# A decoder layer's mixer: the output product in another PSUM bank

### What does this kernel compute?

```python
proj = u @ w_in.T
z, x, B, C, dd_dt, dd_A, trap, angles = split(proj)       # z, x: 256 each, B, C: 128 each
theta = cumsum(tanh(angles) * dt * pi, axis=1)            # sums over the tokens, on TensorE with `upto`
# per head: states decayed by alpha, B and C rotated by theta
y   = ys + D * x
out = y * silu(z)
mix = out @ w_out.T                                       # the output product
x1  = layernorm(u + mix)                                  # the residual sum, then the normalisation
```

### What was edited?

The output product goes to PX1, and its wait for `s_prod` 6 is gone. The token projection of the second sequence of the next group, the next to write PX1, waits for the residual sum. The angle sums take P0 ahead of P1 and wait for the gate product of each bank in turn, and no longer for the residual sum. ScalarE copies the angles in that order too, and the first features wait for their own bank's copy. The last group's first transpose to P0 loses its wait for the residual sum.

```diff
         def angles(act, g):
-            for n, k in enumerate((1, 0)):
-                act.wait_ge(s_theta.sem, s_theta.at(g, n))
-                act.wait_ge(s_frac.sem, s_frac.at(g - 1, 1))
+            for k in range(2):
+                act.wait_ge(s_theta.sem, s_theta.at(g, k))
+                act.wait_ge(s_frac.sem, s_frac.at(g - 1, k))
                 act.activation(ang[:, k, :], (P0, P1)[k][:, :], ACT.Identity, bias=phase[:, 0:1]).then_inc(s_ang.sem, 1)
...
-        def theta(pe, g, output_in_P0=True):
+        def theta(pe, g):
             pe.wait_ge(s_turns.sem, s_turns.at(g, 1))
-            pe.wait_ge(s_prod.sem, s_prod.at(g - 1, 7))
-            for k in (1, 0):
-                if k == 0 and output_in_P0:
-                    pe.wait_ge(s_res.sem, s_res.at(g - 2, 0))
+            for k in range(2):
+                pe.wait_ge(s_prod.sem, s_prod.at(g - 1, 6 + k))
...
-            freed = [(s_ang, 1), (s_ang, 1), (s_prod, 1), (s_prod, 3), (s_prod, 4), (s_prod, 5)]
+            freed = [(s_ang, 0), (s_ang, 1), (s_prod, 1), (s_prod, 3), (s_prod, 4), (s_prod, 5)]
...
-                theta(pe, 0, False)
+                theta(pe, 0)
...
-                    residual_dve(dve, g, P0, xres[par][:, :, :], s_x1, s_res, dve_passed, res, stats, mv)
+                    residual_dve(dve, g, PX1, xres[par][:, :, :], s_x1, s_res, dve_passed, res, stats, mv)
...
                 bank = (PX0, PX1)[b % 2]
                 pe.wait_ge(s_xg.sem, s_xg.at(g, b - 2))
+                if b == 1:
+                    pe.wait_ge(s_res.sem, s_res.at(g - 1, 0))
...
                     pe.wait_ge(s_x1.sem, s_x1.at(0, 3))
-                    pe.wait_ge(s_res.sem, s_res.at(g - 1, 0))
                     transpose_x1(pe, a, t, x1[:, 0:GS, :], P0)
...
                     first_scores(g + 1, 1 - par)
-                    pe.wait_ge(s_prod.sem, s_prod.at(g + 1, 6))
-                    mixer_output(pe, t, g, P0)
+                    mixer_output(pe, t, g, PX1)
```

### What does the profiler show before the change?

The page is one execution under the profiler, slowest core; times in us unless marked ns, Lnnn a source line. Parts: engine busy times, 40 slices in busy tenths (PEclk is TensorE's granted clock), DMA queues, the critical chain, the costliest instruction groups (busy, mean ns, idle before and its releaser), DMA issues. The chain is left out here.

```text
span 625.7 us, 18081 instructions
## 1 busy us (share of the span) xinstructions
PE 570.8 (91%) x6504; PEld 479.7 (77%) x6504; DVE 452.5 (72%) x1134; ACT 279.3 (45%) x548; POOL 223.4 (36%) x287
## 2 busy tenths in 40 slices
PE   6679999999999468999999999688999999999994
PEld 6558888888888356787778778577888888888884
DVE  2856776777777378687778787766887787887863
ACT  2356656665665125565556454434223233233220
POOL 2234336524643674234544556722022022021022
PEclk9989999999999777999999999899999999999998
DMA  7123122212220662544644454000010010110000
GB/s 227 51 80 96 35 69 67 67 50 67 67 67 2 196 177 74 158 122 146 174 131 130 130 153 144 7 2 35 1 35 21 13 34 1 34 34 1 18 18 17
DMA packets 43089, 46.16 MB, mean 74 GB/s; under 512 B 5056, under 2 KB 31328, under 8 KB 43024
## 3 DMA queue, kind: packets, MB, share of 16 engines
q1 hardware_dynamic: 41104, 42.57, 22.9%
q0 software_dynamic: 704, 1.92, 1.1%
q10 hardware_dynamic: 1216, 0.79, 0.5%
HBM read 32.48 MB, written 10.94 MB: 69 GB/s over the span
## 5 line engine op out<-in xcount | busy, mean ns | idle before, releaser
L1982 PE MATMUL bank<-xT_hl_c,w_up 128*128 128x512 f32 x432 | 118.1, 409 | 2.4 <-ACTq L67 2.4
L1903 ACT ACTIVATE sg<-bank 128x512 f32<-128x512 f32 x72 | 42.9, 596 | 105.0 <-PE bank L1982 93.3
L1982 PEld LDWEIGHTS bank<-xT_hl_c,w_up 128*128 128x128 f32 x432 | 76.1, 189 | 15.8 <-ACTq L67 2.6
L1306 DVE TENSOR_REDUCE nmax<-bank 128x4 f32<-128x512 f32 x112 | 72.0, 685 | 22.1 <-PE bank L1463 20.7
L1210 ACT ACTIVATE prob<-bank 128x512 f32<-128x512 f32 x128 | 69.5, 595 | 41.2 <-PE bank L1463 34.3
L1998 PEld LDWEIGHTS bank<-w_down,hid 128*128 128x128 f32 x576 | 74.6, 191 | 5.7
L141 POOL TENSOR_TENSOR rstd<-mv,norm_c 128x4 f32<-128x4 f32 x24 | 5.1, 214 | 199.8 <-DVE mv L135 176.7
L1998 PE MATMUL bank<-w_down,hid 128*128 128x128 f32 x576 | 75.6, 275 | 0.0
L1453 PE MATMUL bank<-neg_i,mask 64*128 64x256 bf16 x512 | 52.4, 284 | 8.3 <-issue 3.0
L1936 DVE TENSOR_TENSOR gu<-sg,bank 128x512 f32<-128x512 f32 x64 | 43.8, 684 | 22.1 <-ACT sg L1903 12.3
L788 POOL TENSOR_TENSOR w_tok<-xg 128x256 f32<-128x256 f32 x32 | 23.8, 743 | 88.2 <-DVE xg L859 62.7
(11 more groups left out here) (222 smaller groups left out, 1164.5 us busy)
## 6 DMA issues: line engine op xcount, KB each, us to landing
rows<-sum_rows_scratch SPq DMA_DIRECT2D x32, 256.0 KB, 3.3
k_stack<-k_scratch SPq DMA_DIRECT2D x32, 128.0 KB, 2.8
q_stack<-q_scratch SPq DMA_DIRECT2D x32, 128.0 KB, 2.8
k_scratch<-k_part SPq DMA_DIRECT2D x16, 192.0 KB, 2.3
q_scratch<-q_part SPq DMA_DIRECT2D x16, 192.0 KB, 2.4
x<-xT_in SPq DMA_DIRECT2D x8, 256.0 KB, 7.6
mask<-mask_in SPq DMA_DIRECT2D x8, 256.0 KB, 3.0
xres<-x_in SPq DMA_DIRECT2D x8, 256.0 KB, 3.6
```

The costliest lines, as they stand in the source:

```text
L1306: dve.tensor_reduce(nmax[:, b, 4 * u:4 * u + 4], (SS0, SS1)[n % 2][:, :].rearrange("p (i k) -> p i k", i=4), AX_X, ALU.max, negate=True).t ...
L1903: act.activation(sg[:, k, :], GG[k][:, :], ACT.Silu).then_inc(a_s.sem, 1)
L1982: mm = pe.matmul(bank[:, :], w_up[:, which, a, c, :], xT_hl[par][:, v, :], start=(n == 0), stop=(n == 2))
```

### What were the times without the change?

| | |
|---|---|
| time, median of 3 runs | 627.01 us (625.69 to 627.44) |
| the profiled execution: its own time, its span | 627.42 us, 625.7 us |
| TensorE matmul (PE) busy | 570.8 us, 91% of the span |
| TensorE weight load (PEld) busy | 479.7 us, 77% |
| VectorE (DVE) busy | 452.5 us, 72% |
| ScalarE (ACT) busy | 279.3 us, 45% |
| GpSimd (POOL) busy | 223.4 us, 36% |
| TensorE busy in 40 equal slices, in tenths | `6679999999999468999999999688999999999994` |
| granted TensorE clock in the same slices, in tenths | `9989999999999777999999999899999999999998` |

### What was expected?

The prediction took TensorE to bound the mixer's groups: about 0.3 us saved in each of six or seven groups makes 1.8 to 2.2 us, of which about 1.9 gets through, giving 625.1 us, range 623.4 to 627.1 us.

### What happened to the run time?

The edit hardly moved the run time (-0.43%).

The changed kernel takes 624.3 us (median of 22 runs, 621.96 to 627.1), the kernel before 627.0 us beside it (22 runs, 624.45 to 631.67). The ratio is 0.9957, with a 95% interval of 0.9942 to 0.9973, so it is faster by 0.27 to 0.58%, about 2.7 us.

What follows compares the result with a forecast made beforehand.

Steps and rivals of the forecast that it cites:

- TensorE bounds the mixer, so its idle time is time of the kernel: In the mixer's steady groups, TensorE was said to be busy without gaps but for 0.30 us ahead of every second output product.
- About 0.3 us per group, 1.8 to 2.2 us in all: In the mixer, removing two TensorE waits was to save about 0.3 us in each of six or seven groups.
- a mean distance of 21.27 us between output products less the 20.96 us between the last two: Mixer groups: three from 107.40 to 171.20 take 21.27 us each, the next 20.96 without such a wait; about 0.3 us gain.
- the angle sums' wait: In the mixer, the angle sums span 2.29 us, their second half waiting for the residual sum, which starts at 109.65.
- the 0.30 us at every second output product: In the mixer, TensorE idles 0.30 us there, waiting for VectorE's first gate product because both use the same bank.
- The token projection's new wait for the residual sum costs nothing: Next group's second token projection, at 112.80, waits for a residual sum ending at 110.34, 2.46 us early, so no cost.
- The way to a slower kernel that was named: Residual sum some 3 us later delays the token projection: 0.6 us in each of seven groups, 4.2 us, 631.2 us.
- The handover to the attention passes most of the gain on: After the mixer TensorE idles 3.63 us for `xT_hl`; that chain moves up with the last group, passing about 1.9 us.
- The gain of about 1.9 us that was forecast: Whole kernel: the part of the mixer's 1.8 to 2.2 us expected to get through, attention and expert stages unchanged.
- a change within 0.3%: Whole kernel's time: chance 0.48 for within 0.3%, against 0.45 for faster and 0.07 for slower by over 0.3%.

### Why was the prediction right, and what it missed?

The main cause of the 2.7 us is that two waits of TensorE went, in each of the mixer's groups: the output product no longer waits for VectorE's first gate product, and the angle sums no longer wait for the residual sum. With both put back, and the first features' wait with them, while the output product stayed in the new bank, the kernel took 1.0002 times the time of the kernel before (0.9985 to 1.0019). The changed kernel takes 0.9957 times (0.9942 to 0.9973). The last of the three waits concerns the preparation ahead of the groups alone. The bank matters through the waits that it forces, and by itself brings nothing that can be measured.

- **TensorE bounds the mixer, so its idle time is time of the kernel.** Right. From the second angle sums to the seventh output product the profiled execution fell from 146.79 to 144.33 us, 2.46 us. With the output product's wait put back alone it was 145.85 us, with the residual sum's alone 145.64, so that they cost 1.52 and 1.31 us.
- **About 0.3 us per group, 1.8 to 2.2 us in all.** Right in kind, too small: the groups gave 2.46 us, and five of the six distances between output products fell by 0.35 to 0.41 us. The term that was mis-sized is the gain per group. It was taken as a mean distance of 21.27 us between output products less the 20.96 us between the last two, which was read as free of waits. Those 20.96 us were not free: the angle sums in them still waited for the residual sum, and their span fell from 2.10 to 1.95 us and the distance to 20.80. On the other side the mean of 21.27 fell to 20.88 only, as a pause of VectorE in one of its three groups stays. The first error made the gain 0.16 us per group too small, the second 0.08 us too large, so some of the closeness is luck. The prediction named the angle sums' wait, and yet called TensorE free of gaps but for the 0.30 us at every second output product. There were more, which print no idle time between matmuls: 0.27 us among the weight loads of every second angle sums, and about 0.10 us ahead of the output products between. In the angle sums of the last group not even the weight loads show idle time, and only their span is longer, 2.02 us against 1.87.
- **The token projection's new wait for the residual sum costs nothing.** Right. After the change TensorE's list of waits holds none for the residual sum. The sum ends at 108.04 and the token projection starts at 110.16, 2.12 us later, where 2.46 us were forecast. The way to a slower kernel that was named, a residual sum some 3 us later, did not come up.
- **The handover to the attention passes most of the gain on.** Right. From the seventh output product to the first value projection it is 24.80 us before and 24.78 after, and 24.48 to 24.94 in the kernels with waits put back. From there to the end all six profiled executions took between 408.27 and 408.90 us.
- **What was left out.** The change also lets the first features start after the copy of their own half of the angles, and the prediction gave no term to that. In the preparation, from the first to the second angle sums, it took 0.67 us off the profiled execution: ScalarE no longer waits for TensorE's second sums at the end. With that wait put back alone this stretch took 19.27 us again, and 18.62 without. With the output product's wait put back alone, and with the residual sum's alone, the features started as early, but a lower TensorE clock behind them took the gain back: 19.13 and 19.32 us. The groups give 2.46 us and this stretch between nothing and 0.67 us, which fits the 2.7 us of the medians (1.7 to 3.6 us by the interval). How often the clock takes the second part was not measured.

The gain of about 1.9 us that was forecast lies inside the measured interval of 1.7 to 3.6 us. The times alone therefore cannot tell it from 2.7 us, while the timelines show the steps that were too small or left out. The forecast gave a little more chance to a change within 0.3% than to a gain above it; the median moved by 0.43%, and the interval, from 0.27%, holds both.

The Trainium skill, in "PSUM — Partial Sum Buffer", section "PSUM bank collisions raise a hardware error", has the rule to guard PSUM by bank and quadrant with semaphores, and not by address. By that rule a product into the old bank may not overlap VectorE's reading of the gate half in it. The old bank needed its waits for the data as well: the output product would overwrite a gate half that VectorE has still to read, and the angle sums a product that it has still to add. No run here let the two overlap, so the collision itself is not shown. The Trainium skill, in "Perfetto Trace Analysis", section "Matmuls", advises that independent groups of matmuls rotate through different banks, so that emptying one overlaps the next group. The trace agrees: the residual sum of 0.69 us now runs beside the angle sums and does not hold their second half back.

### What carries over to other kernels?

When a buffer is shared in turn by several products, look for the bank whose next writer comes latest, and check that its last reader is an instruction the product waits for anyway. Here the odd sequences' bank was next written well after the residual sum had read it, and its last reading was over before `y` was ready. When an interval is used as a yardstick without waits, compare the spans of its matmuls and weight loads with those of the same work elsewhere before calling it free: a wait between two matmuls of one row can print no idle time and only lengthen the row. When a wait is moved onto a smaller event, follow the start-up as well as the steady groups.

### What did the runs show of the hardware?

At the end of the preparation, before the second angle sums, TensorE idles, for 3.5 us in the kernel before and for 5.0 us after the change, as some of its matmuls now come earlier while the next ones wait for VectorE as before. The six matmuls behind the idle time ran at a granted clock of 0.50 to 0.53 (the lower level, 1.2 GHz) in five of the six kernels. During the six after those it read 1.00 in the kernel before, 0.86 in the changed kernel (2.09 us for them) and 0.50 in the kernels with the output product's wait or the residual sum's wait put back alone (2.70 us with the former). At 1.00 the kernel before needed 2.07 us for the same six, as 0.31 us of that was a wait for VectorE, so the 0.86 cost next to nothing. An earlier start thus lengthened the idle time in front of other matmuls, and in two executions of three the clock took the gain back. That the longer idle time is what kept the clock down fits these executions, and was not tried by itself.

The recorded clock and the durations do not agree everywhere. In the kernel with all waits back it read 1.00 during the first six matmuls behind the idle time too, and yet they took the same 2.85 us. And the first features of the preparation, six matmuls of 512 columns, ran at a recorded 1.00 in the kernel before and took 2.90 us, where six such matmuls take 1.68 us in the groups.

Twice in the mixer, two groups apart, VectorE pauses 0.36 to 0.39 us for nothing that the profile shows, where its loop of two groups starts anew. A delay of 0.14 us that TensorE takes shortly before that point is free, since the next scores wait for VectorE anyway. Ahead of the last group there is no such pause, and with the residual sum's wait put back alone TensorE there kept a delay of 0.21 us.
